# A graph network on one core: attention loop and gathers written out, sixteen block numbers in one read

## What was changed

The attention loop of each engine, the loops of GpSimd's gathers and that of the transfers into the attention's buffers become straight code: 52 batches and 832 tiles per pass, each with constant counts and offsets. The gathers take their indices from the sorted list itself, without the copy of 8 or 16 of them into a small buffer ahead of each group. In a batch of the attention, VectorE reads all 16 block numbers at once behind the first messages, and TensorE reads those of batch n+2 at the start of batch n, where each read eight at two places. The increments of the semaphore `pace`, which nothing waits for, go away in these stages. The bias is added in each of the first 32 batches and no longer in two of every three. The loops of the two passes of sums on TensorE and VectorE stay. In the parts left out of the diff, the functions of ScalarE, TensorE and VectorE lose their `pace` increments in the same manner as shown.

```diff
--- before.py
+++ after.py
...
@@ -371,10 +368,10 @@
         full_rows = (NB - 1) * P
         TURN_BANK = 4
 
-        def load_blocks(engine, s, t):
+        def load_blocks(engine, s, t, n=HALF):
 
             return nc.values_load_multi_w_load_instructions(
-                sblk[s][0:1, bass.ds(t, HALF)], engines=[engine], min_val=0, max_val=NB - 1,
+                sblk[s][0:1, bass.ds(t, n)], engines=[engine], min_val=0, max_val=NB - 1,
                 skip_runtime_bounds_check_because="made by a minimum with NB - 1 of a block of a node or more")[1]
 
         block = ctx.enter_context(nc.Block())
...
@@ -462,27 +459,23 @@
 
             def load_places(n):
                 sp.wait_ge(loc_squares, n)
-                sp.dma_start(loc_row, locd.rearrange("t e -> (t e)")[bass.ds(n * 16 * P, 16 * P)].partition_broadcast(P)).then_inc(loc_in, 16)
-
-            def load_segments(n, r):
-                sp.dma_start(seg[:, r, :], segd[bass.ds(n * 16, 16), :].unsqueeze(1).to_broadcast([16, H, SEG])).then_inc(seg_in[r], 16)
+                sp.dma_start(loc_row, locd.rearrange("t e -> (t e)")[n * 16 * P:(n + 1) * 16 * P].partition_broadcast(P)).then_inc(loc_in, 16)
+
+            def load_segments(n):
+                r = n % 3
+                sp.dma_start(seg[:, r, :], segd[n * 16:(n + 1) * 16, :].unsqueeze(1).to_broadcast([16, H, SEG])).then_inc(seg_in[r], 16)
                 sp.dma_start(chain[0:1, r, :].rearrange("p (k h j) -> p k h j", k=2, j=17),
-                             chaind[bass.ds(n, 1), :, :].unsqueeze(2).to_broadcast([1, 2, H, 17])).then_inc(seg_in[r], 16)
-                sp.dma_start(cont[0:1, r, :], contd[:, bass.ds(n * 16, 17)]).then_inc(seg_in[r], 16)
+                             chaind[n:n + 1, :, :].unsqueeze(2).to_broadcast([1, 2, H, 17])).then_inc(seg_in[r], 16)
+                sp.dma_start(cont[0:1, r, :], contd[:, n * 16:n * 16 + 17]).then_inc(seg_in[r], 16)
 
             for n in range(3):
-                load_segments(n, n)
+                load_segments(n)
             for n in range(3):
                 load_places(n)
-            with sp.Fori(1, NBATCH // 3) as it:
-                for r in range(3):
-                    load_places(3 * it + r)
-                    sp.wait_ge(old_ready, 3 * it + r - 2)
-                    load_segments(3 * it + r, r)
-            for n in range(NBATCH // 3 * 3, NBATCH):
+            for n in range(3, NBATCH):
                 load_places(n)
                 sp.wait_ge(old_ready, n - 2)
-                load_segments(n, n % 3)
+                load_segments(n)
 
             sp.wait_ge(summed, 48 + 16 * (NBATCH - 1))
             sp.dma_start(x_all[:, KEPT:NB, :], x1d.rearrange("(b p) d -> p b d", p=P)).then_inc(x1_in, 16)
...
@@ -521,32 +514,18 @@
             pool.memset(x_all[:, NB - 1, :], 0.0).then_inc(x_tail_zero, 1)
             pool.memset(accf, 0.0).then_inc(accf_zero, 1)
 
-            def gather(k, from_table, to, idx, free, first):
-
-                done = k * (HALVES + 1)
-                if k:
-                    pool.wait_ge(idx_copied, done)
-                    pool.wait_ge(free, first)
-                pool.tensor_copy(idxst[:, 0, 0:HALF], idx[:, 0:HALF]).then_inc(idx_copied, 1)
-                with pool.Fori(0, HALVES // 4) as it:
-                    for j in range(4):
-                        n = 4 * it + j
-                        pool.tensor_copy(idxst[:, (j + 1) % 4, 0:HALF], idx[:, bass.ds(n * HALF + HALF, HALF)]).then_inc(idx_copied, 1)
-                        pool.wait_ge(idx_copied, done + n + 1)
-                        pool.sem_inc(pace, 1)
-                        for u in range(HALF):
-                            slot = (j % 2) * HALF + u
-                            if u % 4 == 0:
-                                pool.wait_ge(free, first + HALF * n + u + 4)
-                                pool.sem_inc(pace, 1)
-                            pool.indirect_dma_start(to(slot), None, from_table,
-                                                    bass.IndirectOffsetOnAxis(idxst[:, j, u:u + 1], 0)).then_inc(gathered[slot], 16)
+            def gather(s):
+                for t in range(T):
+                    if t % 4 == 0:
+                        pool.wait_ge(agg_done, s * T + t + 4)
+                    pool.indirect_dma_start(rows[:, t % 16, 0:D], None, table[s],
+                                            bass.IndirectOffsetOnAxis(sidx[s][:, t:t + 1], 0)).then_inc(gathered[t % 16], 16)
 
             pool.wait_ge(sorted_out, 2)
             for s in range(2):
                 for q in range(2):
                     pool.wait_ge(stage_out[q], 16 * 2 * NB * (s + 1))
-                gather(s, table[s], lambda u: rows[:, u, 0:D], sidx[s], agg_done, s * T)
+                gather(s)
             pool.wait_ge(deg_ready, 1)
             for b in range(NB):
                 a = x_all[:, b, :]
@@ -564,36 +543,14 @@
             pool.wait_ge(idx_ready, 1)
             pool.wait_ge(x1_done, 1)
             pool.wait_ge(x1_out, 16)
-            done = 2 * (HALVES + 1)
-            pool.wait_ge(idx_copied, done)
             pool.wait_ge(agg_done, 2 * T + RING)
-
-            def next_indices(n, j):
-                pool.tensor_copy(idxst[:, j, :], sidx[0][:, bass.ds(n * 16, 16)]).then_inc(idx_copied, 1)
-
-            def gather_batch(n, r, behind):
-                if behind is not None:
-                    for q in range(4):
-                        pool.wait_ge(fetched[(r + 1) % 3][q], 64 * behind)
-                        pool.sem_inc(pace, 1)
-                next_indices(n + 1, (r + 1) % 3)
-                pool.wait_ge(idx_copied, done + n + 1)
-                pool.sem_inc(pace, 1)
-                for q in range(4):
-                    pool.wait_ge(summed, 16 * n + 4 * q + 4)
-                    pool.sem_inc(pace, 1)
-                    for u in range(4 * q, 4 * q + 4):
-                        pool.indirect_dma_start(ring[r][:, u, :], None, gtab,
-                                                bass.IndirectOffsetOnAxis(idxst[:, r, u:u + 1], 0)).then_inc(fetched[r][q], 16)
-
-            next_indices(0, 0)
-            for n in range(3):
-                gather_batch(n, n, 1 if n == 2 else None)
-            with pool.Fori(1, NBATCH // 3) as it:
-                for r in range(3):
-                    gather_batch(3 * it + r, r, it + (r + 1) // 3)
-            for n in range(NBATCH // 3 * 3, NBATCH):
-                gather_batch(n, n % 3, (n - 2) // 3 + 1)
+            for n in range(NBATCH):
+                for u in range(16):
+                    if u % 4 == 0:
+                        pool.wait_ge(summed, 16 * n + u + 4)
+                    t = 16 * n + u
+                    pool.indirect_dma_start(ring[n % 3][:, u, :], None, gtab,
+                                            bass.IndirectOffsetOnAxis(sidx[0][:, t:t + 1], 0)).then_inc(fetched[n % 3][u // 4], 16)
 
             pool.wait_ge(den_ready, 1)
             pool.wait_ge(x1_in, 16)
...
@@ -716,42 +673,34 @@
             def one_hots_T(n):
                 act.wait_ge(loc_in, 16 * (n + 1))
                 act.wait_ge(look_psum, n)
-                act.sem_inc(pace, 1)
                 nc.scalar.activation(ohT, loc_row, ACT.Square, bias=minus_p[:, 0:1]).then_inc(loc_squares, 1)
                 act.wait_ge(loc_squares, n + 1)
-                act.sem_inc(pace, 1)
                 nc.scalar.activation(ohT, ohT, ACT.Relu, bias=ones32[:, 0:1], scale=-2.0).then_inc(ohT_ready, 1)
 
             def one_hots_1(n, h):
                 act.wait_ge(summed, 16 * n + 8 * h + 40)
-                act.sem_inc(pace, 1)
                 for u in range(h * HALF, (h + 1) * HALF):
-                    nc.scalar.activation(oh[:, u, :], iota_row[:, :], ACT.Square, bias=minus_loc[:, bass.ds(n * 16 + u, 1)]).then_inc(oh_squares, 1)
+                    nc.scalar.activation(oh[:, u, :], iota_row[:, :], ACT.Square, bias=minus_loc[:, n * 16 + u:n * 16 + u + 1]).then_inc(oh_squares, 1)
                 act.wait_ge(oh_squares, 16 * n + 8 * h + 8)
-                act.sem_inc(pace, 1)
                 part = oh[:, h * HALF:(h + 1) * HALF, :]
...
@@ -774,12 +723,8 @@
             one_hots_1(0, 0)
             weights(0, 0)
             take_look_up(1)
-            with act.Fori(0, NLOOP) as it:
-                for r in range(3):
-                    batch(3 * it + r, r, NBATCH)
-            for n in range(3 * NLOOP, NBATCH):
+            for n in range(NBATCH):
                 batch(n, n % 3, NBATCH - n)
-
 
         @block.tensor
         def _(pe):
@@ -912,16 +857,18 @@
                     node_row(b - 1)
             node_row(NB - 1)
 
-            def look_up(n, q):
+            def look_up(n, q, blks):
                 if q == 0:
                     pe.wait_ge(ohT_ready, n + 1)
                     pe.wait_ge(look_copied, n)
-                blks = load_blocks(mybir.EngineType.PE, 0, n * 16 + q * HALF)
                 for u in range(8 * q, 8 * q + 8):
```

(49 more changed lines are left out.)

## The program it belongs to

```python
h = jnp.maximum(_layernorm(x, axis=-1), 0.0)
# first layer, feat = h, 16 relations
proj = jnp.einsum('ni,rio->rno', feat, Wf)
m_forward = segment_sum(norm_f[:, None] * (proj[etypes, src] + bias_f), dst, num_segments=n)
m_backward = ...  # the same with Wb, src and dst exchanged
s = feat @ loop_weight
x = x + s + s + self_bias + m_forward + m_backward
h = jnp.maximum(_layernorm(x, axis=-1), 0.0)
# second layer, 8 heads
h = (h @ W).reshape(N, 8, 32)
e = leaky_relu((h * att_src).sum(-1)[src] + (h * att_dst).sum(-1)[dst], 0.2)
e_exp = jnp.exp(e - segment_max(e, dst)[dst])
alpha = e_exp / segment_sum(e_exp, dst)[dst]
out = segment_sum(alpha[:, :, None] * h[src], dst)
x = x + out.reshape(N, 256) + b1
```

## The kernel as it stood

| | before |
| --- | --- |
| median of 3 executions (lowest to highest) | 4661.19 us (4658.56 to 4666.02) |
| the profiled execution, its own time | 4661.45 us |
| its span in the trace | 4659.4 us |
| granted TensorE clock over the span, share of full speed | 0.785 |
| busy: PE, DVE, POOL, ACT | 81%, 55%, 59%, 28% |
| 700 to 2000 us (second table, first pass): PE, DVE, POOL busy; clock | 96%, 42%, 67%; 0.98 |
| 2000 to 2600 us (in the second pass): PE, DVE, POOL busy; clock | 83%, 48%, 79%; 0.56 |
| 3100 to 4450 us (attention, in the main): PE, DVE, POOL busy; clock | 67%, 64%, 68%; 0.71 |

### Its profile

One profiled execution on the slowest core, in us unless ns is written; L12 is line 12 of the kernel. 1 busy time (PEld: TensorE's weight loads), 2 busy tenths in 40 slices (PEclk: granted clock), 3 DMA queues, 4 the chain that ended last, 5 costly groups with the idle time before them and its releaser, 6 DMA issues.

```text
span 4659.4 us, 56522 instructions
## 1 busy us (share of the span) xinstructions
PE 3789.5 (81%) x11150; PEld 2130.1 (46%) x11151; DVE 2582.7 (55%) x5471; ACT 1283.8 (28%) x2543; POOL 2748.8 (59%) x2913
## 2 busy tenths in 40 slices
PE   6899899899999999878888888765677667667773
PEld 2444444455555555433333333324455445445452
DVE  7668675144444444444444444446566666666667
ACT  2553333222222222200000000003454544444442
POOL 1000000277777777777777777777766666666662
PEclk9999999999999999965555555658676776776766
DMA  6233233566666666643333333342433334344353
GB/s 193 107 145 139 108 130 145 186 203 205 204 205 204 205 204 205 169 102 97 97 97 98 98 97 98 98 70 95 123 114 106 112 110 110 108 112 112 105 111 85
DMA packets 244687, 618.61 MB, mean 133 GB/s; under 512 B 55093, under 2 KB 107465, under 8 KB 244546
## 3 DMA queue, kind: packets, MB, share of 16 engines
q0 software_dynamic: 119808, 330.72, 27.6%
q1 hardware_dynamic: 124738, 286.52, 17.1%
HBM read 388.98 MB, written 228.06 MB: 132 GB/s over the span
## 4 chain that ended last, share of the span: by engine, by line
PE 48%; POOL 16%; issue 15%; DVE 12%; DVEq 3%; DMA 3%; SPq 1%; ACT 1%; POOLq 0%; ACTq 0%
PE bank L866 15%; POOL arena L542 13%; PE bank L813 10%; PE bank L959 9%; PE bank L875 8%; PE bank L921 4%; DVE arena L1087 2%; DMA arena<-table,idxst 2%; DVE arena L1427 2%; DVE arena L1088 2%; DVEq L376 2%; POOL xin L555 1%; POOL xr L557 1%; PE bank L822 1%; DVE wreg L1367 1%
## 5 line engine op out<-in xcount | busy, mean ns | idle before, releaser
L542 POOL DMA_INDIRECT arena<-table,idxst x1664 | 1696.1, 1019 | 480.9 <-issue 402.3
L875 PE MATMUL bank<-arena 128*128 128x257 f32 x3328 | 1366.4, 527 | 240.0 <-DMA arena<-table,idxst 148.7
L875 PEld LDWEIGHTS bank<-arena 128*128 128x128 f32 x3328 | 716.3, 244 | 992.4 <-issue 472.4
L866 PE MATMUL bank<-wreg,hT 128*128 128x512 f32 x1568 | 742.3, 596 | 9.8 <-ACT hT L678 9.8
L813 PE MATMUL bank<-wreg,hT 128*128 128x512 f32 x1568 | 705.4, 603 | 19.3 <-ACT wreg L625 18.7
L1282 DVE TENSOR_TENSOR arena<-arena,bank 128x257 f32 x832 | 352.2, 423 | 642.8 <-PE bank L875 583.6
L1282 DVE TENSOR_TENSOR wreg<-wreg,bank 128x257 f32 x832 | 352.0, 423 | 570.7 <-PE bank L875 525.7
L530 POOL COPY idxst<-sidx 128x8 int32<-128x8 int32 x2 | 0.4, 194 | 874.2 <-DMA table<-wreg 874.2
L1427 DVE TENSOR_TENSOR arena<-arena,bank 128x264 f32 x832 | 355.8, 428 | 206.2 <-PE bank L959 114.5
L813 PEld LDWEIGHTS bank<-wreg,hT 128*128 128x128 f32 x1568 | 300.2, 194 | 359.1 <-issue 354.4
L684 ACT COPY wreg<-bank 128x512 f32<-128x512 f32 x392 | 229.6, 586 | 793.0 <-PE bank L866 793.0
(11 more groups left out here) (194 smaller groups left out, 3515.6 us busy)
## 6 DMA issues: line engine op xcount, KB each, us to landing
table<-wreg SPq DMA_DIRECT2D x392, 512.0 KB, 2.9
arena<-table,idxst POOLq DMA_INDIRECT x1664, 2.9
wreg<-locd SPq DMA_DIRECT2D x52, 512.0 KB, 3.8
hTd<-hT SPq DMA_DIRECT2D x49, 128.0 KB, 2.6
xin<-hTd SPq DMA_DIRECT2D x49, 128.0 KB, 3.0
xr<-in_x SPq DMA_DIRECT2D x6, 896.0 KB, 11.1
wreg<-segd SPq DMA_DIRECT2D x52, 96.5 KB
arena<-gtab,idxst POOLq DMA_INDIRECT x288, 2.9
```

The source lines that it names most:

```text
L542: pool.indirect_dma_start(to(slot), None, from_table, bass.IndirectOffsetOnAxis(idxst[:, j, u:u + 1], 0)).then_inc(gathered[slot], 16)
L866: mm = nc.tensor.matmul(bank[g % 2][:, :], hT[:, 0, c, :], wrel[:, 2 * g:2 * g + 2, c, :], start=(c == 0), stop=(c == 1))
L875: nc.tensor.matmul(bank[4 + u % 4][:, 0:DA], oh[:, u, :], rows[:, u, 0:DA], start=True, stop=True).then_inc(agg_done, 1)
```

## Forecast, written ahead of the run

GpSimd paces the second pass of sums, TensorE bounds the first; gains against the longer read sum near zero at a linear price, about -85 us with a fixed read cost: 4648 us, 8 in 10 between 4580 and 4695.

## Timing with the edit

Change in run time: -2.5%.

The changed kernel takes 4540.26 us (median of 4 executions, 4536.89 to 4553.62) against 4662.64 us beside it: a ratio of 0.9747, 95% interval 0.9726 to 0.9768. Faster, by about 122 us. The profiled execution's span is 4539.8 us, its granted clock 0.804.

The account below looks back on a forecast made before the run.

Parts of the forecast that it names:

- Gathers: Second pass of sums: gathers written out without index copies save some 0.09 us per eight, about 9 us over 104 groups.
- Loop turns: Attention: sixteen turns, each with 3.25 us of VectorE waiting only for its own instructions, go away: about -52 us.
- Constant waits: Attention: constant waits and dropped increments shorten VectorE's small gaps, 0.3 to 0.6 us per batch, -15 to -30 us.
- The longer read: First half of every attention batch: VectorE's read of sixteen, if linear, adds 1.6 us before the scan, about +80 us.
- The read in the middle of the batch: Middle of each attention batch: dropping the 1.56 us read gives little back, TensorE being the busier engine in that half.

## Afterwards

### Why the prediction was right and wrong

4648 us (4580 to 4695) was forecast and 4540 us measured, 40 us below the range. Faster was the likelier side and came true, but by two terms that stood in the sum at 9 us and at next to nothing. The steps that the forecast weighed against each other did come out near zero: the loop turns gave 45.0 us, the rest of the first halves of the batches 7.7 us, and the way from a batch's messages to its first scan, with the longer read, cost 64.5 us.

**Main cause.** Of the 119.6 us between the two profiled executions, 42.4 us are gained by the end of the second pass of sums and 73.6 us in the attention, where the second halves of the batches (from VectorE's last maxima to its last add) alone gave 85.4 us. The gain in the passes is that of the written-out gathers, with which alone the kernel took 4600 us (its profiled execution, of 4615 us, has 35 us of the gain there): without the index copies fewer of GpSimd's gathers run into VectorE's one-hot builds, the instructions that make the one-hot matrices of eight tiles. With the copies put back into the otherwise changed kernel it took 4587 us instead of 4540 us, and the gathers of that pass that last over 1.05 us rose from 68 to 132 (127 before the change). The gain in the attention comes only when straight code and the read of sixteen numbers meet: straight code with reads of eight took 4627 us, reads of sixteen in the old loops 4674 us (4640 to 4705). What makes the difference is mostly the granted clock of TensorE in the second half of a batch. With the reads of eight, the second of which stands in the middle of the batch, that half took 16.8 us at 0.50, 11.6 to 11.8 us at 0.85 and 11.5 to 11.7 us at 1.00 (means); without a read there 11.4 us at 0.86 and 10.0 us at 1.00. The changed kernel meets 1.00 and 0.86 in turn; straight code with reads of eight 0.85 and 0.50; the kernel before 0.85 in most batches and 0.61, on the mean, in eight.

**Gathers, forecast 9 us.** The forecast was that gathers without index copies save the copies' own price and nothing else. Wrong, mis-sized fourfold: the second pass gave 34.7 us (1117.4 to 1082.7). The price of the copies themselves was right, 6.5 us in the gaps between gathers and 3 us in the gathers just behind a copy. The step that failed took the other gathers as unchanged: the time that gathers last beyond 0.95 us fell from 66.6 to 38.5 us. The Trainium skill, page "SBUF — State Buffer", section "SBUF: two separate sides", says that a VectorE instruction with two SBUF inputs and a GpSimd instruction that reads SBUF exclude each other on a pair of ports that they share, and that the one that starts first holds it for its whole instruction. The traces agree in the main: a gather that starts 0.4 us after a build, which has two SBUF inputs, lasts 1.65 us. At the border the measurement decides: gathers that start up to 0.03 us after a build last 0.95 us.

**Loop turns, forecast 52 us.** The forecast was that sixteen idle times of VectorE, one where each loop goes round, go away. Right: the step from the last add of a batch to the next messages fell from 51.8 to 6.8 us over the batches. In the loop VectorE's compare-and-branch at 3826.98 us was followed by its next register instruction at 3830.34 us. The Trainium skill, page "Runtime: NRT & Kernel Launch", section "Instruction fetch mechanics", says that a taken branch stalls for a fetch when its target is not in the window of two pages of instructions that the sequencer holds. The traces fit that: VectorE's loops in the passes of sums, with 81 recorded instructions a turn, go on 0.29 us after the branch, the attention's, with 384, 2.96 us after it (medians). No run here separates a fetch from the rest of the turn.

**Constant waits, forecast 15 to 30 us.** The forecast was that constant counts and dropped increments shorten VectorE's small gaps. Right in kind and a little more: with reads of eight in both, straight code shortened the step from messages to scan by 26.2 us (108.9 to 82.7) and the rest of the first half by 10.6 us. VectorE's read starts 0.50 us ahead of the messages, while the instructions before them still run, and no longer 0.14 us ahead; the scan follows 0.12 us behind the read instead of 0.30 us. Constant counts and dropped increments are not separated.

**The longer read, forecast 80 us.** The forecast was that one read of sixteen in place of eight adds its longer time ahead of the scan. The mechanism was right, the read goes by the number: 1.83 us for eight, 3.59 us for sixteen. Within straight code it costs 89.5 us ahead of the scan (82.7 to 172.2); against before, 64.5 us.

**The read in the middle of the batch, "gives little back".** This step failed most. The forecast was that dropping the second read of eight, in the second half of the batch, gives next to nothing, because TensorE is the busier engine in that half, and put no price on TensorE's clock. The second halves fell by 85.4 us. In batches 1 to 48 the mean half fell by 1.73 us, 83 us in all. By the lengths at equal clock, an estimate: 24 halves without the read at 1.00 (9.97 against 11.4 to 11.7 us) and 24 at 0.86 (11.40 against 11.74 us) make some 42 to 49 us; the other 34 to 41 us are the clock, 32 us of them the eight halves of 15.8 us that no longer occur. TensorE's and VectorE's reads in the middle went away together, and no run separates them. That the clock sets the length is shown by ten added matmuls in the first half, of no use to the output: they took straight code with reads of eight from 4627 to 4557 us, and the second halves near 0.50 from 24 to 4. Why each order of work meets its own rhythm of clock levels stays open; so does the spread of reads of sixteen in loops, of which only the fastest execution was profiled.

### What to carry to other kernels

Cut a pipelined stage into steps and set each step's time beside the granted clock before calling an engine the bound at one speed: here the same 56 matmuls took 9 or 16.7 us of TensorE. Two parts of a change can each lose alone and win together when they move that rhythm, as straight code and the longer read did here, so measure all four combinations before judging one part. On GpSimd, count the gathers that last longer than the usual one and look at what VectorE starts just before them; where a gather starts can cost more than the instruction that moved it.

### What was not expected of the hardware

- A gather that starts 0.2 to 0.8 us into a one-hot build of 1.22 us takes 1.2 to 1.9 us in place of 0.95 us. The border is sharp: the 37 gathers of the changed kernel's second pass that start within 0.04 us of a build's start take 0.95 us, and the one that starts 0.05 us into a build takes 1.98 us.
- A read of registers has next to no fixed part: 1.83 us for eight and 3.59 us for sixteen on VectorE, and 3.79 us for sixteen on TensorE's sequencer, where the matmuls behind it wait (3.42 us without work).
- Added matmuls that nobody reads made a kernel 70 us faster (4627 to 4557 us) and another 120 us slower (4540 to 4661 us); in the second they stood behind a read of registers in TensorE's queue.
- A loop turn of VectorE costs about 3 us in the attention (384 recorded instructions a turn) and 0.3 us in the passes of sums (81 a turn).
